# Graph attention, two layers: node work by chunk pairs during the items, a gate on GpSimd, and fused row operations

**Trace summary.** One profiled execution on the slowest core, in us unless ns is written; L12 is line 12 of the kernel. 1 busy time (PEld: TensorE's weight loads), 2 busy tenths in 40 slices (PEclk: granted clock), 3 DMA queues, 4 the chain that ended last, 5 costly groups with the idle time before them and its releaser, 6 DMA issues.

```text
span 1233.2 us, 15005 instructions
## 1 busy us (share of the span) xinstructions
PE 1023.2 (83%) x4289; PEld 667.7 (54%) x4290; DVE 997.8 (81%) x1505; ACT 561.2 (46%) x1525; POOL 674.8 (55%) x552
## 2 busy tenths in 40 slices
PE   6996688888888888886994998599998998998970
PEld 4553556666555555553884554244444444446860
DVE  6753899999999999998886844699999999993238
ACT  2000477777777777775004000266555556660012
POOL 1276488888888888881000020377777777740014
PEclk9998699999999999998997999699999999998995
DMA  7224377777667767751005032388888888860001
GB/s 265 104 58 157 111 206 197 196 200 197 196 191 195 201 197 196 200 183 77 1 0 198 33 104 103 129 261 266 264 266 261 260 267 265 265 195 34 0 26 63
DMA packets 46661, 203.05 MB, mean 165 GB/s; under 512 B 9190, under 2 KB 9816, under 8 KB 46376
## 3 DMA queue, kind: packets, MB, share of 16 engines
q0 software_dynamic: 35776, 170.96, 46.6%
q1 hardware_dynamic: 10856, 31.73, 7.0%
HBM read 190.43 MB, written 12.23 MB: 164 GB/s over the span
## 4 chain that ended last, share of the span: by engine, by line
PE 42%; DVE 29%; issue 18%; ACT 6%; DMA 2%; POOL 1%; DVEq 1%; ACTq 0%; SPq 0%; POOLq 0%
PE ps L1194 13%; DVE z L909 13%; PE ps L1326 11%; PE ps L1285 10%; DVE z L957 7%; PE ps L1295 5%; ACT gring L593 3%; DVE lgt L927 1%; DVE lgt L931 1%; ACT dlt L589 1%; PE ps L1329 1%; POOL gring L497 1%; DMA gring<-fs_table,srcq 1%; DVE gmax L934 1%; DMA fring<-fd_table,dstrow 1%
## 5 line engine op out<-in xcount | busy, mean ns | idle before, releaser
L497 POOL DMA_INDIRECT gring<-fs_table,srcq x344 | 431.8, 1255 | 302.2 <-DMA fs_table<-vres 163.0
L1285 PE MATMUL ps<-gring,ident 128*128 128x388 f32 x1376 | 499.7, 502 | 87.7 <-POOL gring L525 36.8
L1285 PEld LDWEIGHTS ps<-gring,ident 128*128 128x128 f32 x1376 | 249.2, 191 | 297.9 <-POOL gring L525 61.7
L585 ACT ACTIVATE gring<-gring 128x96 f32<-128x96 f32 x1032 | 278.8, 360 | 1.4
L909 DVE TENSOR_TENSOR z<-gring,ps 128x1540 f32<-128x1540 f32 x86 | 151.1, 1756 | 29.4 <-PE ps L1295 29.4
L909 DVE TENSOR_TENSOR z<-gring,fring 128x1552 f32<-128x1552 f32 x86 | 153.5, 1785 | 17.0 <-DMA fring<-fd_table,dstrow 11.7
L962 DVE SCALAR_TENSOR_TENSOR z<-z,a 128x770 f32<-128x770 f32 x172 | 158.5, 959 | 1.5
L957 DVE SCALAR_TENSOR_TENSOR z<-z,a 128x1536 f32<-128x1536 f32 x86 | 152.3, 1771 | 2.9
L1326 PE MATMUL ps<-vres,gring 128*128 x564 | 146.7, 401 | 4.0 <-DVE gring L1061 3.5
L502 POOL DMA_INDIRECT fring<-fd_table,dstrow x86 | 110.3, 1282 | 71.2 <-DMA fd_table<-vres 29.0
L593 ACT ACTIVATE gring<-gring,dlt 128x776 f32<-128x776 f32 x172 | 147.9, 930 | 1.4
(11 more groups left out here) (215 smaller groups left out, 832.5 us busy)
## 6 DMA issues: line engine op xcount, KB each, us to landing
gring<-fs_table,srcq POOLq DMA_INDIRECT x344, 4.7
fs_table<-vres SPq DMA_DIRECT2D x10, 388.0 KB, 2.4
fd_table<-vres SPq DMA_DIRECT2D x10, 388.0 KB, 2.5
gring<-in_L_gnn_W1s_dram SPq DMA_DIRECT2D x1, 2304.0 KB, 10.2
vres<-in_L_gnn_W1d_dram SPq DMA_DIRECT2D x1, 2304.0 KB, 18.2
gring<-in_L_gnn_Wos_dram SPq DMA_DIRECT2D x1, 2304.0 KB, 11.9
vres<-in_L_gnn_Wod_dram SPq DMA_DIRECT2D x1, 2304.0 KB, 17.3
h_saved<-vres SPq DMA_DIRECT2D x1, 1920.0 KB, 8.9
```

Of the source, the lines that this page charges most:

```text
L497: po.indirect_dma_start(gring[:, u, j, :], None, fs_table[l], bass.IndirectOffsetOnAxis(ap=srcq[:, t, j:j + 1], axis=0))\
L585: last = nc.scalar.activation(part, part, ACT.Copy, scale=gring[:, u, j, D + h:D + h + 1])
L1285: last = mm(ps[:, 2 * u + hf, 0:HALF], ident[:, :], gring[:, u, j, hf * HALF:(hf + 1) * HALF], start=(at == 0), stop=(at == G - 1), skip_g ...
```

**Starting point.**

| what | us |
|---|---|
| median of 3 runs (lowest, highest) | 1236.3 (1234.57, 1237.9) |
| the profiled execution's own time | 1234.92 |
| its span, first to last instruction | 1233.2 |
| TensorE matmul busy, of the span | 1023.2 (83%) |
| VectorE busy | 997.8 (81%) |
| ScalarE busy | 561.2 (46%) |
| GpSimd busy | 674.8 (55%) |

**Task.**

```
dst = (625 * uniform(20000) ** 2.0).astype(int32)           # then sorted, src with it
fs, fd = x @ Ws + bs, x @ Wd + bd
logits = einsum('ehd,hd->eh', leaky_relu(fs[src] + fd[dst], 0.2), attn)
ex = exp(logits - segment_max(logits, dst)[dst])
out = elu(segment_sum(ex / segment_sum(ex, dst)[dst] * fs[src], dst))
# layer 0: h = layer_norm(out + h);   layer 1: y = x + layer_norm(out)
```

**Patch.** Nodes are done in three groups, chunks (0, 1), (2, 3) and (4), each as soon as the items of the group are done; the counts at which the groups end are worked out on the chip. The denominators of all chunks share one PSUM bank, so an item of a later group waits until VectorE has read those of the earlier group: GpSimd loads the item's gate from memory, waits on the count, and raises `item_go`, for which TensorE waits. All 47 one-hots have buffers of their own. They are made ahead of the nodes. In layer 0, ScalarE scales every fourth tile, head by head. The ELU, the layer norm and the residual take fewer row operations, VectorE takes over the additions that GpSimd did, and GpSimd does no row work in the nodes. The loops over items are unrolled. The weights of the layer norm, and one weight matrix of layer 1, are loaded earlier. The transposes of a chunk stand ahead of the projection of the chunk before. Removed lines of the nodes are cut; `h_ready[1]` counts the finished chunks of layer 0.

```diff
+        HOTS = ITEMS * P
+        hots = gflat[:, 0:HOTS].rearrange("p (i n) -> p i n", i=ITEMS)
...
+        def node_row(c):
+            return gflat[:, HOTS + c * D:HOTS + (c + 1) * D] if c < 4 else xt[:, c, :]
+        def elu_row(c):
+            at = (NC - RING + c % 2) * D
+            return zflat[:, at:at + D]
...
+        GROUPS = ((0, 1), (2, 3), (4,))
+        BY_ACT = 4
...
                 sp.wait_ge(dlt_ready[l], QT)
+                sp.dma_start(lnw, params[l][5].partition_broadcast(P)).then_inc(ln_in, 16)
+                sp.dma_start(lnb, params[l][6].partition_broadcast(P)).then_inc(ln_in, 16)
...
-                sp.wait_ge(item_mm[l], ITEMS)
-                sp.dma_start(lnw, params[l][5].partition_broadcast(P)).then_inc(ln_in, 16)
-                sp.dma_start(lnb, params[l][6].partition_broadcast(P)).then_inc(ln_in, 16)
                 if l == 0:
-                    load_weights(1)
+                    sp.wait_ge(item_mm[0], KC * D // P)
+                    load_weights(1, (0,))
+                    sp.wait_ge(item_mm[0], ITEMS)
                     load_biases(1)
+                    load_weights(1, (1,))
...
@@ -548,14 +568,10 @@
                 nc.gpsimd.memset(cb["zrow"][0:1, :], 0.0).then_inc(comb_const, 1)
                 nc.gpsimd.iota(cb["iota"], pattern=[[1, P]], base=0, channel_multiplier=0,
                                allow_small_or_imprecise_dtypes=True).then_inc(comb_const, 1)
...
+                for i in range(ITEMS):
+                    gate = po.value_load(gates[0:1, i:i + 1], min_val=1, max_val=len(GROUPS))
+                    po.wait_ge(den_read[l], gate)
+                    po.sem_inc(item_go[l], 1)
...
@@ -636,30 +652,37 @@
                 cb = combine_views(heads[l])
                 act.wait_ge(w_arg, l + 1)
                 nc.scalar.activation(cb["mT"][0:QT, :, :], cb["mT"][0:QT, :, :], ACT.Exp).then_inc(wT_ready, 1)
+                if l == 0:
+                    act.wait_ge(w_ready, 1)
+                    for t in range(1, QT, BY_ACT):
+                        for h in range(H1):
+                            part = vres[:, t, h * (D // H1):(h + 1) * (D // H1)]
+                            last = nc.scalar.activation(part, part, ACT.Copy, scale=wq[:, t, h:h + 1])
+                        last.then_inc(quads_scaled, 1)
                 def elu_part(c):
                     act.wait_ge(mean_ready, NC * l + c + 1)
...
+                    if l == 0:
+                        step(nc.scalar.activation(elu_row(c), node_row(c), ACT.Relu, scale=-1.0))
+                        nc.scalar.activation(elu_row(c), elu_row(c), ACT.Exp, scale=-1.0).then_inc(elu_exp, 1)
+                    else:
+                        nc.scalar.activation(elu_row(c), node_row(c), ACT.Exp, bias=minus1[:, 0:1]).then_inc(elu_exp, 1)
+                for group in GROUPS:
+                    if l == 0 and group[0] == NC - 1:
+                        copy_hT(1, 0)
+                    if l and group[0] == NC - 1:
+                        step(nc.scalar.activation(spare[:, :], spare[:, :], ACT.Exp))
+                    for c in group:
+                        if c >= 2:
+                            act.wait_ge(elu_read, NC * l + c - 1)
+                        elu_part(c)
+                    for c in group:
+                        sqrt_var(NC * (l + 1) + c + 1, rstd[:, c:c + 1])
                 if l == 0:
...
+                    for c in range(1, NC):
...
+            step(ts(wsel[:, :], chunkof[:, :], 2.0, None, ALU.is_ge))
+            for k, c in ((0, 2), (1, 4)):
+                if k:
+                    step(nc.vector.scalar_tensor_tensor(wsel[:, :], chunkof[:, :], float(c), wsel[:, :],
+                                                        ALU.is_ge, ALU.add))
+                step(ts(picked[0:1, :], chunkof[0:1, 0:QT], float(c), None, ALU.is_lt))
+                step(nc.vector.reduce_sum(shift[0:1, k:k + 1], picked[0:1, :], axis=AX.X))
+                step(ts(picked[0:1, 0:ITEMS - QT], chunkof[0:1, QT:ITEMS], float(c), None, ALU.is_lt))
+                step(nc.vector.reduce_sum(shift[0:1, 2 + k:3 + k], picked[0:1, 0:ITEMS - QT], axis=AX.X))
+            step(tt(group_end[0:1, :], shift[0:1, 0:2], shift[0:1, 2:4], ALU.add))
+            step(ts(gates[0:1, 0:ITEMS], wsel[0:1, :], 1.0, None, ALU.add))
...
+            def hot(l, i):
                 H = heads[l]
                 cb = combine_views(H)
...
+                if l == 0 and i < QT and i % BY_ACT != 1:
+                    row = vres[:, i, 0:D].rearrange("p (h d) -> p h d", h=H)
+                    tt(row, row, bc(wq[:, i, :], 2, D // H), ALU.mult)
+                if l == 0:
+                    last = ts(hots[:, i, :], cb["iota"], rel[:, i:i + 1], None, ALU.is_equal)
+                else:
+                    last = ts(hots[:, i, :], cb["iota"], rel[:, i:i + 1], wsel[:, i:i + 1], ALU.is_equal, ALU.mult)
+                last.then_inc(hot_ready[l], 1)
+            def make_hots(l):
+                ve.wait_ge(sum_mm[l], QT * G)
                 ve.wait_ge(comb_const, 2 * l + 2)
+                ve.wait_ge(w_ready, l + 1)
+                ve.wait_ge(sum_saved[l], QT)
+                nc.vector.memset(stats[0:1, 0, 0:1], 0.0).then_inc(den_read[l], 1)
                 if l == 0:
...
+                    tt(vres[:, :, D:ROW], vres[:, :, D:ROW], wq[:, :, :], ALU.mult)
+                for i in range(ITEMS):
+                    hot(l, i)
+                if l:
+                    ve.wait_ge(ln_in, 64)
+                    ve.wait_ge(kept_in, 32 + 16 * KEPT_X)
+                    for c in range(NC):
+                        tt(kept(c), kept(c), lnb, ALU.add).then_inc(kept_biased, 1)
             def nodes(l):
...
                 H = heads[l]
...
+                for g, group in enumerate(GROUPS):
+                    if g < 2:
+                        ends = ve.value_load(group_end[0:1, g:g + 1], min_val=2 * g + 2, max_val=ITEMS)
+                        ve.wait_ge(item_mm[l], ends)
+                    else:
+                        ve.wait_ge(item_mm[l], ITEMS)
+                    a, b = group[0], group[-1] + 1
+                    dcol = psf[:, NC * D + 8 * a:NC * D + 8 * b].rearrange("p (c h) -> p c h", h=8)[:, :, 0:H]
+                    dn = den[:, a:b, 0:H]
+                    ts(dn, dcol, 1e-30, None, ALU.max).then_inc(den_read[l], 1)
+                    ve.wait_ge(den_read[l], g + 2)
+                    step(nc.vector.reciprocal(dn, dn))
+                    for c in group:
+                        pc = psf[:, c * D:(c + 1) * D].rearrange("p (h d) -> p h d", h=H)
+                        if l:
+                            ts(node_row(c), psf[:, c * D:(c + 1) * D], den[:, c, 0:1], 1.0, ALU.mult, ALU.add)\
+                                .then_inc(mean_ready, 1)
+                            continue
+                        tt(node_row(c).rearrange("p (h d) -> p h d", h=H), pc, bc(den[:, c, 0:H], 2, D // H), ALU.mult)\
+                            .then_inc(mean_ready, 1)
+                    if g == 0:
+                        ve.wait_ge(kept_in, (32, 32 + 16 * KEPT_X)[l])
+                    for c in group:
+                        v = node_row(c)
                         ve.wait_ge(mean_ready, NC * l + c + 1)
                         ve.wait_ge(elu_exp, NC * l + c + 1)
...
                         if l == 0:
...
+                            last = nc.vector.scalar_tensor_tensor(v, v, 1.0, elu_row(c), ALU.add, ALU.max)
                         else:
...
+                            last = nc.vector.scalar_tensor_tensor(v, elu_row(c), 1.0, v, ALU.min, ALU.max)
+                        last.then_inc(elu_read, 1)
+                        ve.wait_ge(elu_read, NC * l + c + 1)
+                        if l == 0:
+                            step(tt(v, v, kept(c), ALU.add))
+                        step.need(var_of(c, v))
+                        step(nc.vector.bn_aggr(mv[:, c, :], stats[:, c, :]))
+                        ts(rstd[:, c:c + 1], mv[:, c, 1:2], EPS, None, ALU.add).then_inc(var_ready, 1)
                         ve.wait_ge(ln_in, 32 * (l + 1))
...
+                        if l:
+                            step.note(nc.vector.scalar_tensor_tensor(v, v, mv[:, c, 0:1], lnw, ALU.subtract, ALU.mult))
+                    for c in group:
+                        v = node_row(c)
+                        ve.wait_ge(sd_ready, NC * (l + 1) + c + 1)
+                        step(nc.vector.reciprocal(rstd[:, c:c + 1], rstd[:, c:c + 1]))
+                        if l:
+                            ve.wait_ge(kept_biased, c + 1)
+                            nc.vector.scalar_tensor_tensor(v, v, rstd[:, c:c + 1], kept(c), ALU.mult, ALU.add)\
+                                .then_inc(y_ready, 1)
                         else:
...
+                            step(ts(v, v, mv[:, c, 0:1], rstd[:, c:c + 1], ALU.subtract, ALU.mult))
+                            step(tt(v, v, lnw, ALU.mult))
```

(147 more changed lines are left out.)

**Predicted.** The prediction took the items as bound by TensorE, so the two tails behind them count. 1236.3 − 20 (layer 1) − 9 (layer 0) + 5 (costs) gave near 1212 us, 8 times in 10 between 1202 and 1224.

**Outcome.** Change in run time: -3.2%.

The changed kernel takes 1196.9 us (median of 4 runs, 1195.6 to 1199.7) against 1236.6 us (median of 4; the forecast started from 1236.3 us, the median of three of them): a ratio of 0.9683, 95% interval 0.9662 to 0.9705, or 39.7 us faster. The forecast was 1212 us with a range from 1202 to 1224; the way was right, the gain larger than the range allowed. The profiled execution was the slowest of the four (1199.67 us; span 1197.5 us), 35.7 us under the span of before, so stretches of the two traces add up to 35.7 us and not to 39.7.

A forecast was written before the change was run, and what follows sets the result against it.

The forecast's parts named there:

- a gain of 20 us in layer 1 and 9 in layer 0: Node work moved from behind the items to beside them: 20 us gained in layer 1, 9 us in layer 0.
- about 18 us: End of layer 1: group two's end, one chunk's row operations, ScalarE's exponential and root, and the store take about 18 us.
- near item 29 and near item 42: Estimate from 64% and 90.5% of edges: first group ends near item 29, second near item 42.
- seven to ten: Behind layer 1's last item: some seven to ten row operations of up to 0.96 us each.
- "12" us after the last item: Layer 0's end: the first projection starts 12 us after the last item, where it was 17.5 us.
- about when item 29 ends: Layer 0: VectorE's 32 tile scalings at 0.96 us and 47 one-hots at 0.28 us take 44 us, until about then.
- nearly 4: Hiding the 0.95 us gaps ahead of four projections brings nearly 4 us more.
- 5 in all: Costs: two gates per layer stall TensorE about 1 us each; later first item and extra preparation perhaps 1 us; 5 us.
- The way to the other side: GpSimd's gate per item, if over 1.55 us, paces all 94 items; at 2.1 us, about 1264 us; slower 5%.

**Why the prediction was wrong in size.**

**The main cause of the gain** is that node work runs beside the items. With the nodes of layer 1 alone put behind all items the kernel took 1220.4 us, with those of layer 0 alone 1224.5 us, against 1196.9 us. The prediction named this mechanism; a term was mis-sized. It forecast a gain of 20 us in layer 1 and 9 in layer 0 against 5 us of costs, 24 us in all. In the profiled executions these terms are 27.2 us, 15.0 us (8.8 ahead of the projections, 6.2 in them) and 6.5 us: 35.7 us.

**The term that failed: "about 18 us" behind the last item of layer 1.** It was 11.6 us: 1.4 us of group two (chunks 2 and 3), 7.1 us of chunk 4, 3.1 us of store. About half of the error is the estimate that the groups end "near item 29 and near item 42". The gates in the trace stand after 27 and 40 items, so the last group has 7 items, not 5, and group two had 3 us more to hide under, in each layer. The estimate spread the share of the edges over all 43 tiles. Packed by the kernel's rule into groups of four with one destination, the reference's draw (seed 0) fills only 40.8 of them, which puts the borders at 27 and 40 items, tiles of two chunks counted twice; the last two tiles are empty room, and their items still run, with those of chunk 4. The other half, some 3.4 us, lies in the row operations of the nodes, which the prediction took as "seven to ten" without adding them up. That the fused rows are this half is argued and not shown: with the rows of layer 1 not fused the stretch was 15.6 us, and 3 us more for two items fewer would give about 18.6.

**Layer 0: the first projection "12" us after the last item.** It was 8.7, for the same reason: two items more to hide under are 3 us. The forecast also had VectorE done with the scalings and the one-hots only "about when item 29 ends", after 44 us. 32 scalings and 47 one-hots took 37 us, because an operation starts ahead of the recorded end of the one before (a one-hot starts 0.87 us after the start of a scaling that lasts 0.96 us). VectorE then idled 8.15 us at the first gate. So the quarter of the tiles that ScalarE scales saves little: with VectorE scaling all, TensorE waited 1.25 us longer.

**The gaps ahead of four projections: "nearly 4" us.** The mechanism was right: the four gaps of 0.95 us went. The stretch of the projections shortened by 6.2 us, since three things came on top that the forecast did not have. One block of transposes (0.66 us) moved ahead of the first projection, into the 8.7 us. Each of the four projections that followed a gap became 0.24 us shorter in the chain of waits, 7.74 us in place of 7.98, mostly because its first matmul now starts 0.17 us ahead of the end of the transposes. And the first projection took 9.44 us at a mean granted clock of 0.83 in place of 10.25 us at 0.78. With the transposes put back behind the projections the stretch took 5.8 us longer.

**The costs: "5 in all".** They came to 6.5 us in the trace, but not where they were forecast. The four stalls at gates put the items back by about 0.6 us each, 2.6 together, against 4. The items of both layers grew by 3.8 us, those stalls and the slower second item of layer 0 (2.66 us in place of 1.40) included. The stretches ahead of the first items grew by 1.8 us in each layer; in layer 0, 1.7 us of that are the eight matmuls that took 4.50 us in place of 2.80 at a lower granted clock. Only the stretch up to the last projection of layer 0 became shorter, by 0.9 us.

**Fused rows** were not priced apart. With the rows of layer 1 not fused, the stretch behind its last item was 15.6 us in place of 11.6: fusing is worth 4 us there, and only for the work that does not hide.

**The way to the other side**, GpSimd passing a gate in 2.1 us, was the right suspect with a wrong price. In the changed kernel's trace the load of a gate took 0.29 us, and seven gates behind the last opening were passed in about 4 us, some 0.55 us each, under the 1.52 us of an item.

What stays open: 4 us between the difference of the medians (39.7) and that of the profiled spans (35.7). The changed kernel's profiled execution was its slowest; which stretch was faster in the others isn't recorded. Open too is what lowered the clock at the end of the stretch ahead of layer 0's items, and where the 1.8 us ahead of those of layer 1 come from.

**What to carry to other kernels.**

When work behind a stage becomes ready by parts, start each part at its own count, and look for what the parts share: here one bank of denominators, read at each border for 0.5 us. Count the work that is left when the last part begins in the units that the engine executes (7 items here, two of them of empty tiles), not in those of the input (a tenth of the edges), since that decides how much hides. Fusing and moving operations pay only in the part that still hangs out.

**What the hardware showed that was not expected.**

Beside a row multiplication of GpSimd, a VectorE tensor_scalar, which has one tensor input, took 2.5 to 3.8 times as long. Two lines' instructions in the kernel before, and the same kind of operation in the kernel after, where GpSimd does no row work (minimum, median and maximum, ns):

```profile
L1100 DVE TENSOR_SCALAR vres<-vres x5: 559/2042/2132, 1198.8 to 1220.0; 128x768 f32<-128x768 f32 x5
```

```profile
L1105 DVE TENSOR_SCALAR vres<-vres x6: 671/674/1711, 671.2 to 1225.4; 128x768 f32<-128x768 f32 x6
```

```profile
L1162 DVE TENSOR_SCALAR gring<-gring,mv,rstd x4: 678/680/680, 642.0 to 666.4; 128x768 f32<-128x768 f32 x4
```

In the timeline of the kernel before, the two of L1100 at 0.56 us started while GpSimd was idle; the three of 2.04 to 2.13 us, and the one of L1105 at 1.71 us, ran beside one of its row multiplications. Each of these four ended 0.41 to 0.42 us after that multiplication did, wherever it had started, which looks like a wait for its end (the profile's spans of GpSimd are rough). Not every operation with one input was slowed: the statistics of the layer norm (two of 128x384) kept their 1.02 us beside GpSimd's additions. The Trainium skill, "GPSIMD Engine Reference", Specifications, says that GpSimd shares its interfaces to the memory with VectorE and that VectorE instructions in a two-port mode or with two inputs contend. The trace fits that but does not show in which mode L1100 ran. L1091, with two inputs, stayed at 0.96 us; the GpSimd multiplication beside it took 2.58 us, where another took 1.80. What this alone was worth was not tried apart: with the overlap of layer 1 taken away, fused rows, an idle GpSimd and the new order of the nodes together shortened the end by 4.6 us.
